# Five changes of order in a two-layer kernel: unused rows, weights and rows, the end of a block, a GpSimd wait, the heads

## The edit

Five edits. (1) In block 1 the unused rows of the eight experts, all issued by ScalarE's queue before, are issued by two queues, four by ScalarE's and four by SyncE's, the latter ahead of the weights. (2) In both blocks SyncE issued the weights of the first five tiles, then waited for scatters and unused rows, then issued the rows of five tiles; now it issues weights of two tiles, waits, issues the rows of these two, and then weights and rows by turns. (3) Both blocks are made with `no_gpsimd_drain=True`. (4) In the last loop of block 1 GpSimd waits, after its root for the next sequence, for VectorE's shift (`nm_ok`) made from it, before its additions. (5) TensorE's eight products of the later heads, all ahead of the first step of block 2, stand at the ends of its first three steps, three in each; VectorE copies them out three in a step from its third step, where it copied four in each of its first two.

```diff
-            block = l0.enter_context(nc.Block())
+            block = l0.enter_context(nc.Block(no_gpsimd_drain=True))
...
                 need(sp, misc_full, B - 1, 3)
+                sp.wait_ge(pad_ok.sem, 1)
+                for e in range(E0 // 2, E0):
+                    r = sp.value_load(pad[0:1, e:e + 1], min_val=0, max_val=E0 * CAP0 - TM)
+                    sp.dma_start(xs_d[bass.ds(r, TM), :].rearrange("(p j) d -> p j d", j=2), unused).then_inc(padded.sem, 16)
                 need(sp, tables_ok, 0, 1)
-                for i in range(NW):
-                    weights(i)
+                weights(0)
+                weights(1)
                 sp.wait_ge(spare.sem, 32)
                 sp.wait_ge(padded.sem, 16 * E0)
                 saved(sp, scattered, B, K0)
-                for i in range(NW):
+                tokens(0)
+                tokens(1)
+                for i in range(2, NW):
+                    weights(i)
                     tokens(i)
...
                     if s + 1 < B:
                         root_source(s + 1)
+                        need(pool, nm_ok, s + 1, 1)
                     if s < B:
                         add_biases(s)
...
                 act.wait_ge(pad_ok.sem, 1)
-                for e in range(E0):
+                for e in range(E0 // 2):
...
-            block = l1.enter_context(nc.Block())
+            block = l1.enter_context(nc.Block(no_gpsimd_drain=True))
...
-                for i in range(NW1):
-                    weights(i)
+                weights(0)
+                weights(1)
                 sp.wait_ge(padded1.sem, padded1.at(E1, 0))
                 for j, s in enumerate(put1):
                     sp.wait_ge(s.sem, s.at(len(range(j, B, NX)), 0))
-                for i in range(NW1):
+                tokens(0)
+                tokens(1)
+                for i in range(2, NW1):
+                    weights(i)
                     tokens(i)
...
-                for h in range(NH):
-                    head(h)
                 for s in range(B + 4):
...
                     narrow_squares(s - 1)
+                    for h in range(3 * s, min(3 * s + 3, NH)):
+                        head(h)
...
-                    for h in range(4 * s, min(4 * s + 4, NH)):
+                    for h in range(max(3 * s - 6, 0), min(max(3 * s - 3, 0), NH)):
                         keep_head(h)
```

## What the kernel has to compute

```python
h = concat([tokens(x), txt], 1)                 # (16, 325, 128)
h = h + attention0(layernorm(h))                # scores + a small tanh network on each pair
h = h + experts0(layernorm(h))                  # 8 experts of width 512, top 2, gelu
h = h + attention1(layernorm(h))                # 8 heads: (q k^T + dm) / den, then v; gate, wo, fc1, gelu, fc2
h = h + experts1(layernorm(h))                  # 16 experts of width 128, top 3, swiglu, and a shared one
```

## The kernel as it stood

| | us |
|---|---|
| median of three runs | 1385.1 |
| lowest and highest | 1381.23, 1387.83 |
| profiled execution, its own time | 1385.62 |
| its span in the profile | 1383.8 |
| TensorE busy | 1051.7 (76%) |
| VectorE busy | 866.7 (63%) |
| ScalarE busy | 789.2 (57%) |
| GpSimd busy | 676.6 (49%) |
| GpSimd scatters of block 2's steps (line 1338), 144 | 154.8, 1.075 each |
| GpSimd scatters of the second experts (line 1368), 152 | 147.6, 0.971 each |
| GpSimd's two additions in a step of the last loop of block 1 (lines 501, 503) | 1.00 each |

### Profiler output for the unedited kernel

The page is one execution under the profiler, slowest core; times in us unless marked ns, Lnnn a source line. Parts: engine busy times, 40 slices in busy tenths (PEclk is TensorE's granted clock), DMA queues, the critical chain, the costliest instruction groups (busy, mean ns, idle before and its releaser), DMA issues. The chain is left out here.

```text
span 1383.8 us, 24815 instructions
## 1 busy us (share of the span) xinstructions
PE 1051.7 (76%) x7196; PEld 794.3 (57%) x7196; DVE 866.7 (63%) x3536; ACT 789.2 (57%) x1745; POOL 676.6 (49%) x728
## 2 busy tenths in 40 slices
PE   5899899999861989995678589998999437777620
PEld 3445454545440889994457567777777325555510
DVE  3467677776653444444886457888886635555558
ACT  3988797988840566663455078888886112222210
POOL 1022424233333355554454024888888747777740
PEclk8999999999985899997999767778787559999965
DMA  3121412120114577772443211222111156656547
GB/s 126 63 71 36 177 36 67 38 65 25 42 37 147 159 222 226 227 234 99 130 154 106 82 47 44 66 63 66 48 29 31 43 143 183 184 180 179 181 166 231
DMA packets 101990, 154.16 MB, mean 111 GB/s; under 512 B 19136, under 2 KB 81168, under 8 KB 101600
## 3 DMA queue, kind: packets, MB, share of 16 engines
q1 hardware_dynamic: 80064, 119.95, 28.4%
q0 software_dynamic: 18176, 29.96, 6.4%
q10 hardware_dynamic: 3616, 2.66, 0.7%
HBM read 101.57 MB, written 50.85 MB: 110 GB/s over the span
## 5 line engine op out<-in xcount | busy, mean ns | idle before, releaser
L776 ACT ACTIVATE arena<-v_all,hq 128x325 f32<-128x325 f32 x656 | 302.3, 552 | 0.0
L1368 POOL DMA_INDIRECT y_d<-y_t,goal_u x152 | 147.6, 971 | 61.8 <-issue 43.2
L1338 POOL DMA_INDIRECT xs_d<-xr,slot_u x144 | 154.8, 1075 | 39.7 <-issue 39.1
L488 POOL DMA_INDIRECT y_d<-arena,goal_u x96 | 98.7, 1028 | 106.7 <-issue 74.7
L586 PE MATMUL bank<-arena,wa 128*32 128x325 f32 x1312 | 146.2, 451 | 0.0
L468 POOL DMA_INDIRECT xs_d<-xq,pos_u x96 | 100.4, 1046 | 36.7 <-issue 27.3
L459 POOL TENSOR_TENSOR rs<-ve,neghalf 128x3 f32<-128x3 f32 x16 | 14.1, 881 | 177.5 <-DVE ve L898 177.5
L1536 PE MATMUL bank<-w_t,h_t 128*128 128x128 f32 x304 | 54.8, 305 | 51.3 <-DVE h_t L1910 51.0
L693 PE MATMUL bank<-arena 128*128 128x128 f32 x768 | 93.4, 275 | 0.0
L693 PEld LDWEIGHTS bank<-arena 128*128 128x128 f32 x768 | 89.6, 192 | 0.0
L1529 PE MATMUL bank<-xT_t,w_t 128*128 128x256 f32 x304 | 84.3, 402 | 1.9 <-issue 1.2
(11 more groups left out here) (317 smaller groups left out, 2853.8 us busy)
## 6 DMA issues: line engine op xcount, KB each, us to landing
arena<-in_w SPq DMA_DIRECT2D x48, 578.0 KB, 3.9
w_t<-in_w SPq DMA_DIRECT2D x76, 192.0 KB
x_t<-xs_d SPq DMA_DIRECT2D x76, 131.0 KB
yg<-y_d SPq DMA_DIRECT2D x16, 576.0 KB, 5.1
v_all<-in_patches SPq DMA_DIRECT2D x16, 492.5 KB, 3.8
arena<-xs_d SPq DMA_DIRECT2D x48, 130.0 KB
arena<-y_d SPq DMA_DIRECT2D x16, 384.0 KB
o_d<-arena SPq DMA_DIRECT2D x16, 204.0 KB, 2.4
```

The source lines that it names most:

```text
L488: pool.indirect_dma_start(y_d, at, y_sb[:, i % NYS, j * D:(j + 1) * D], None).then_inc(y_saved[i % NYS].sem, 16)
L776: last = nc.scalar.activation(th[:, (NQUAD * b + q) % NQ, n - first, :], hk[:, b % 2, :], ACT.Tanh, bias=hq[:, b % 2, GROUPS[n]:GROUPS[n] ...
L1338: pool.indirect_dma_start(xs1_d, at, xr[0:rows, b % NX, n // K1, :], None).then_inc(put1[b % NX].sem, 16)
L1368: pool.indirect_dma_start(y1_d, at, y_t[:, i % NYS, j * D:(j + 1) * D], None).then_inc(y1_saved[i % NYS].sem, 16)
```

## Forecast, written ahead of the run

The prediction took the kernel as stages with different limits, where savings at the handovers should reach the end. Its terms, 8 + 2 + 3.5 + 5 = 18.5 us, gave 1367 us, range 1358 to 1375.

## Measured

Run time went down by 0.96%.

| | before | after |
|---|---|---|
| median | 1385.04 us (8 runs) | 1371.18 us (8 runs) |
| lowest and highest | 1380.64, 1388.46 | 1367.31, 1375.75 |
| ratio, with its 95% interval | | 0.9904 (0.9880 to 0.9929) |
| profiled execution, its own time | 1385.62 | 1374.99 |
| its span in the profile | 1383.8 | 1373.3 |

What follows compares the result with a forecast made beforehand.

Steps and rivals of the forecast that it cites:

- The first experts start earlier, 8 us: Start of block 1's experts: first tile's rows asked for near 438 us instead of 446.1, once the last scatter lands; 8 us less.
- The tiles behind are bound by TensorE, so this should stay: Block 1's experts behind the first tile: bound by TensorE, so the 8 us won at their start should stay.
- The shift, 2 us: Block 1's last loop: VectorE's shift alone needs about 0.2 us instead of 0.96; 2 us over 16 steps, not 12.
- The drain, 3 us and half a microsecond at the end: Between block 1's last stores and block 2: 3 us of a 6 us gap counted as drain, half a microsecond at the end.
- The heads, 5 us: Start of block 2: moving four heads' copies behind the first squares saves 6 us, less 1 us for heads holding up TensorE.
- Weights by turns in block 2 change nothing: Block 2's experts: issuing weights by turns changes nothing, as rows wait for the last scatter there.

## Looking back

### Why the prediction was nearly right in the sum, and where its terms failed

The kernel was forecast at 1367 us (1358 to 1375), 18.5 us faster, and measured at 1371.2, 13.3 us faster by the ratio. The main cause, and the largest part, is the earlier start of the first experts' tiles: with these edits alone the kernel was 5.9 us faster (ratio 0.9957, 0.9943 to 0.9970). The missing drain of GpSimd at the ends of the blocks brought 3.7 us alone, GpSimd's wait for VectorE's shift in the last loop of block 1 2.8, the moved heads nothing (0.9996, 0.9979 to 1.0013). The product of the four ratios is 0.9906, the changed kernel has 0.9904; the new order of weights and rows in block 2 was not run alone. That the sum came out inside the range is in part luck: it left 8 to 9 us to either side, enough to hide a term of 5 us that brought nothing and another that was some 2 us too large.

- **The first experts start earlier, 8 us: right in kind, too large.** The rows of the first tile were forecast to be asked for near 438 us, when the last scatter had landed, instead of 446.1. SyncE did end up waiting for that scatter, but it landed at 440.4 us, 7.0 us after GpSimd had finished issuing it (433.4), and the rows were asked for at 441.2. The forecast allowed it 4.4 us without a row for it; in the kernel before it had already taken 6.9 us (433.6 to 440.6). What the edits brought forward is the landing of the last unused row, from 445.3 to 439.0 us, so only some 5 of the 8 us could be won before the scatter set the time. In both kernels the DMA engines were busy while it was under way (a share of 0.89 and more from 428 to 440 us after, of 0.67 and more from 430 to 442 before); that this is why it lands late is likely, but no run parts it. In the profiles most of the gain comes from the three tiles' weights that no longer stand ahead: with that alone the passage from the first unused rows to the first rows asked for shrank from 19.9 to 15.7 us, with the second queue as well to 14.5 and 15.2. The times are less clear: 2.5 us with the order of the weights alone (0.9966 to 0.9998), 5.9 with both. The Trainium skill, "DMA: Bandwidth & Descriptors", section "Issuing engines are not separate DMA queues", says that transfers started by different engines share the same DMA engines, and that a second issuing engine saves only the time of issuing; the traces agree, as the unused rows were issued by 431.8 us instead of 435.7 and the passage became shorter by 0.5 to 1.2 us only.
- **"The tiles behind are bound by TensorE, so this should stay": right in the times, not in every execution.** TensorE was busy for 159.6 of the 170 us from 465 to 635 us in the kernel before. In the profile of the changed kernel the last scatter of these experts left at 637.97 us (638.06 before), so the lead of 4.9 us was gone. VectorE waits in nearly every tile for an earlier scatter to land (74.4 us in all, 69.6 before), and TensorE's waits for what VectorE makes behind it rose from 9.2 to 13.1 us. But the stage's length, from the first scatter to the last, was between 177.4 and 181.3 us in the profiles of five kernels whose expert code was the same, and 175.2, 179.0 and 182.0 in the three with the new order, the last being the changed kernel. The edits alone, timed, kept their gain.
- **The shift, 2 us: right.** VectorE's shift, an operation on 3 elements in each partition, fell from 0.96 to 0.16 us once GpSimd's additions waited for it, and the sums behind it, which now meet GpSimd's second addition, rose from 1.77 to 2.23, as was feared; a step shrank by 0.24 us. The loop lost 2.7 us with this edit alone and 4.1 in the changed kernel, a difference that stays open; the time by itself is uncertain (2.8 us, ratio up to 1.0000). The Trainium skill, "Trainium Architecture — The Big Picture", section "What this means for kernel authors", says that VectorE and GpSimd share a pair of ports to SBUF by an exclusive lock, not by a split of its rate. The trace agrees: 3 elements took 0.96 us beside an addition of 1.00 us that began 0.07 us earlier.
- **The drain, 3 us and half a microsecond at the end: near in the time, wrong in the place.** Of the 6 us between the last stores' landing and block 2, all went in the profile: from GpSimd's last operation to the first load 8.97 us became 2.92. At the end of the kernel nothing changed (1.28 us from the last issue to the end, then 1.41). The times with this edit alone show 3.7 us (2.2 to 5.4); why not 6 stays open.
- **The heads, 5 us: wrong, this is the step that failed.** The forecast counted the 6 us for which VectorE left the first squares lying, and took off 1 us for heads that hold up TensorE. The squares were indeed taken up at once, but with this edit alone the kernel became no faster (ratio 0.9996), for TensorE became the chain: at the end of each of the first three steps it runs its heads (6.2, 5.7 and 4.4 us, 16.3 in all) ahead of the next step's transposes, while before only 7.75 us of products and 3 us of copies were on the chain. The products were slower there too: in one piece all 96 took 13.0 us at a granted clock of 0.83, a mean of TensorE's levels 0.5 and 1.0; in the three pieces the mean was 0.64, 0.70 and 0.61. With the later heads left out, the first scatter leaves 5.5 to 7.3 us earlier after block 2's start and the kernel is 6.8 us faster, so there was something to win, and this place for them didn't win it. In the changed kernel's profile that start is 2.6 us shorter than before (83.5 against 86.1 us), with the heads moved alone 1.0 us (85.1); five kernels with the heads ahead of the steps show 84.3 to 86.1. Between the changed kernel and that with the heads moved alone, two stretches of the same work differ by 2.3 us: 7.5 and 6.5 us at a granted clock of 1.00 and 0.74 in the former, 8.4 and 7.9 us at 0.80 and 0.57 in the latter. So the clock that an execution meets may move this start as much as the edit does.
- **Weights by turns in block 2 change nothing: right as far as seen.** From the last scatter of the steps to the first scatter of the second experts' results it is 14.85 us before and 14.83 after.

### What to carry to other kernels

A delay ahead of a stage is priced by what the waiting engine waits for last, and by when the next of its waits would have ended: here the unused rows could come 6 us forward, but a scatter that landed at 440.6 us left room for only 5. Take bulk transfers that are not yet needed out of the way first; in these traces the second issuing queue was the smaller part. Work moved off the head of a pipeline into its first steps costs nothing only if the engine that runs it has slack in these steps; look at the chain for that engine and at the clock it has there, not at the wait that vanishes. And where a stage varies by several microseconds from one execution to the next, don't read a gain or a loss of that size from one pair of profiles.

### What the runs showed of the hardware that was not expected

The DMA engines were full at very different rates. These are two stretches of 2 us (length, then busy time and count of PE, PEld, DVE, ACT and POOL, then granted TensorE clock, share of the DMA engines, GB/s). The share adds up the time of all packets under way, so it can pass 1. The first is of the changed kernel; its bytes are almost all those of unused rows, 535 packets of 520 bytes:

```profile
432.00:434.00 2.00, 0.00 (x0) 0.00 (x0) 0.00 (x0) 0.00 (x0) 1.16 (x1) 0.50 1.33 139
```

The second is of the kernel before, weights in packets of 4624 bytes with the last of the unused rows, a tenth of the bytes:

```profile
440.00:442.00 2.00, 0.00 (x0) 0.00 (x0) 0.00 (x0) 0.00 (x0) 0.00 (x0) 0.50 1.04 410
```

With rows of 520 bytes, written to DRAM, the engines moved a third of the bytes that they moved with the weights' rows, read from it, and were as full; which of the two, size or direction, counts is not parted here. The drain on GpSimd cost 6 us in every profile that had it, although GpSimd had issued its last transfer more than 100 us before.
